# Layer norms, transformer layers and the cell in one block with shared buffers, shifted rows by halves

## What was changed

All that follows the second mixture of experts becomes one block. Each layer norm, layer and the cell gives back one function per engine, and these are called one after another. The buffers are allocated once, and so the zero paddings of V and kf are written once. A layer norm waits for each half of X by itself. A norm ahead of a transformer layer, and the last sum of a stack's first layer, write the shifted rows XS by halves of 256 tokens, as two operations of 64 features for each half; XN is written behind that (`keep`). High and low part of the shifted rows are made by halves from XS, by ScalarE and VectorE with all 128 features. The raw weights of the next layer and the second copy of the rotary tables are asked for behind the last swap. The split of the next weights, the order of two down products, fillers and the final store change too.

```diff
@@ layer norm ahead of a layer (norm_front)
-                dve.tensor_tensor(dst[:, piece[s]], ps[:, s, 0:W], rs[:, piece[s]], ALU.mult).then_inc(normed.sem, 1)
+            dve.tensor_tensor(XS[0:DH, half[s]], ps[0:DH, BANKS[s], 0:W], rs[0:DH, half[s]], ALU.mult)
+            hi = min(T, (s + 1) * W + 1)
+            dve.tensor_tensor(XS[DH:P, s * W + 1:hi], ps[DH:P, BANKS[s], 0:hi - s * W - 1], rs[DH:P, s * W:hi - 1],
+                              ALU.mult).then_inc(shifted.sem, 1)
...
@@ its VectorE part also splits piece 2 of the first layer's weights, GpSimd before
-            first.low(pool, (2,))
-                first.low(dve, (0, 1))
+            first.low(dve, (0, 1, 2))
@@ start of a layer
-                act.activation(hTh[DH:P, WIN + 1:], XR[DH:P, 0:T - 1], ACT.Copy).then_inc(shifted_b.sem, 1)
+                for s in range(HALVES):
+                    act.wait_ge(entry.shifted.sem, entry.shifted.at(s + 1))
+                    act.activation(hTh[:, half[s]], XS[:, half[s]], ACT.Copy).then_inc(front_high.sem, 1)
-                pool.memset(hTh[:, 0:WIN].bitcast(F32), 0.0)
-                pool.memset(hTl[:, 0:WIN].bitcast(F32), 0.0)
-                pool.memset(V[:, 0, :], 0.0)
-                pool.memset(kf[:, :, NT * WIN:(NT + 1) * WIN], 0.0).then_inc(padded.sem, 1)
-                pool.tensor_tensor(hTl[DH:P, WIN + 1:], XR[DH:P, 0:T - 1], hTh[DH:P, WIN + 1:].bitcast(F32),
-                                   ALU.subtract).then_inc(shift_low_b.sem, 1)
-                dve.tensor_copy(hTh[0:DH, WIN:], XR[0:DH, :]).then_inc(shifted.sem, 1)
-                dve.tensor_tensor(hTl[0:DH, WIN:], XR[0:DH, :], hTh[0:DH, WIN:].bitcast(F32),
-                                  ALU.subtract).then_inc(shift_low.sem, 1)
+                for s in range(HALVES):
+                    dve.wait_ge(front_high.sem, front_high.at(s + 1))
+                    dve.tensor_tensor(hTl[:, half[s]], XS[:, half[s]], hTh[:, half[s]].bitcast(F32),
+                                      ALU.subtract).then_inc(front_low.sem, 1)
+                entry.keep(dve)
+                dve.wait_ge(entry.kept.sem, entry.kept.at(HALVES))
-                keep_busy(pr, pe, TURN, 4)
@@ SyncE in a layer
-                if split is not None:
-                    split.load_next(sp)
                 ...
                 swap(3, 0)
+                if split is not None:
+                    split.load_next(sp)
+                    split.load_tables(sp, 1)
@@ ScalarE splits the next weights later, VectorE too
                 probs(0, 1)
-                next_high(0)
...
                 probs(3, 0)
+                next_high(0)
@@ end of a layer
                 down_high(2)
+                down_low(2)
                 plain_down(4)
                 down_low(3)
-                down_low(2)
                 plain_down(5)
...
                 multiply(4)
+                if layer == 0:
+                    shift_new(0)
                 multiply(5)
-                finish(0)
-                finish(1)
+                if layer == 0:
+                    shift_new(1)
+                else:
+                    finish(0)
+                    finish(1)
+                def shift_new(s):
+                    dve.wait_ge(dn.sem, dn.at(s + 1))
+                    dve.scalar_tensor_tensor(out=XS[0:DH, half[s]], in0=ps[0:DH, NORMED[s], W:2 * W], scalar=b2[0:DH],
+                                             in1=XR[0:DH, half[s]], op0=ALU.add, op1=ALU.add)
+                    hi = min(T, (s + 1) * W + 1)
+                    dve.scalar_tensor_tensor(out=XS[DH:P, s * W + 1:hi], in0=ps[DH:P, NORMED[s], W:W + hi - s * W - 1],
+                                             scalar=b2[DH:P], in1=XR[DH:P, s * W:hi - 1], op0=ALU.add,
+                                             op1=ALU.add).then_inc(new_shifted.sem, 1)
@@ cell
-                keep_busy(pr, pe, BETA[0], 3)
+                keep_busy(pr, pe, V[0], 1)
@@ the kernel
-        attention("f3", split)
-            layer_norm_phase(pr, "n4", X, XN, load=lambda sp: load_cell(pr, sp, cell))
-            cell_phase(pr, "c4")
-        attention("f5", None)
+        buf = LayerBuffers(pr, ctx)
+        norm_a, _, entry = norm_front(pr, buf, X, None, True, split)
+        layer_a, _, entry = layer_phase(pr, buf, 0, True, split, entry)
+        layer_b, done, _ = layer_phase(pr, buf, 1, True, None, entry)
+        norm_c, normed, _ = norm_front(pr, buf, X, done, False)
+        cell_run, done = cell_phase(pr, buf, normed)
+        norm_d, _, entry = norm_front(pr, buf, X, done, True)
+        layer_d, _, entry = layer_phase(pr, buf, 0, False, None, entry)
+        layer_e, done, _ = layer_phase(pr, buf, 1, False, None, entry)
         with nc.Block() as block:
...
-                sp.dma_start(out, X[:, :]).then_inc(stored, 16)
+                for s in range(2):
+                    c = slice(s * T // 2, (s + 1) * T // 2)
+                    sp.wait_ge(done.sem, done.at(s + 1))
+                    sp.dma_start(out[:, c], X[:, c]).then_inc(stored, 16)
```

More of the change, by code:

```diff
@@ L1 @@
 from contextlib import ExitStack
+from dataclasses import dataclass
 import concourse.bass as bass
@@ L1326, in cell_phase @@
     piece = [slice(s * W, (s + 1) * W) for s in range(PIECES)]
-    with ExitStack() as ctx:
-        def sb(name):
-            return pr.sb(name + tag, [P, T], ctx=ctx)
+    if True:
         def part(name):
             return pr.cell_w[:, CELL_PACK[name][0]:CELL_PACK[name][1]]
-        gate, xp, alpha, beta, v = sb("cell_gate"), sb("cell_xp"), sb("cell_alpha"), sb("cell_beta"), sb("cell_v")
-        bv, h, hsq, hgate, co = sb("cell_bv"), sb("cell_h"), sb("cell_h_squared"), sb("cell_h_gate"), sb("cell_out")
+        gate, xp, alpha, beta = (buf.qf[:, k, :] for k in range(4))
+        v, bv, h, hsq = (buf.oT[:, k, :] for k in range(4))
+        hgate, co = (buf.PT[:, 4 * k:4 * k + 4, :].rearrange("p w q -> p (w q)") for k in range(2))
         proj = pr.step("projected", PIECES)
@@ L1353, in cell_phase, with tensor @@
         IN, BETA, V, ALPHA = (0, 1), (2, 3), (4, 5), (6, 7)
-        with nc.Block() as block:
-            @block.tensor
-            def _(pe):
+        if True:
+            def tensor(pe):
                 pe.wait_ge(pr.cell_in, 16)
                 for s in range(PIECES):
+                    pe.wait_ge(ready.sem, ready.at(s + 1))
                     pe.matmul(ps[:, IN[s], 0:W], lhsT=part("w_in"), rhs=XN[:, piece[s]], start=True,
@@ L1398, in _, with vector @@
                 act.preload_act_table_set(LOG_EXP)
-            @block.vector
-            def _(dve):
+            def vector(dve):
                 def recurrence(s):
@@ L1460, in load, with load_tables @@
     def load(self, sp):
+        self.load_tables(sp, 0)
+    def load_tables(self, sp, layer):
         pr = self.pr
-        for layer in range(2):
-            sp.dma_start(pr.rot[:, layer, :, :].rearrange("p c t -> p (c t)"), pr.tables).then_inc(pr.tables_in[layer], 16)
+        sp.dma_start(pr.rot[:, layer, :, :].rearrange("p c t -> p (c t)"), pr.tables).then_inc(pr.tables_in[layer], 16)
     def load_next(self, sp):
@@ L1495, in next_low, with __init__, sb, pad @@
         engine.wait_ge(self.next_split.sem, self.next_split.at(pieces[-1] + 1))
-def layer_phase(pr, tag, layer, first, split):
+@dataclass
+class Engines:
+    tensor: object
+    scalar: object
+    vector: object
+    sync: object = None
+    gpsimd: object = None
+@dataclass
+class Entry:
+    shifted: object
+    kept: object
+    keep: object
+class LayerBuffers:
+    def __init__(self, pr, ctx):
+        def sb(name, shape, dt=F32):
+            return pr.sb(name, shape, dt, ctx)
+        C, TAIL, W = len(HB), 2 * len(HB) - 2, T // 2
+        self.XS = sb("shifted", [P, T])
+        self.hTh, self.hTl = sb("hTh", [P, T], F32R), sb("hTl", [P, T], F32R)
+        self.sq = sb("sq_", [P, 2, T])
+        self.rot_a, self.rot_b, self.rot_c = (sb(name, [P, ROT_RING, T]) for name in ("rot_a", "rot_b", "rot_c"))
+        self.qf = sb("qf", [P, PAIRS, T])
+        self.kn = sb("kn", [P, PAIRS, T])
+        self.kf = sb("kf", [P, PAIRS, 2 * (NT + 1) * WIN])
+        self.cr, self.cq = sb("cr", [P, PAIRS * NW]), sb("cq", [P, PAIRS * NW])
+        self.V = sb("V", [P, NW, HEADS * DH])
+        self.mx = sb("mx", [P, NW])
+        self.nb, self.sm, self.rsm = sb("nb", [P, 2, NW]), sb("sm", [P, 2, NW]), sb("rsm", [P, 2, NW])
+        self.Pr = sb("Pr", [P, 2, NW, P])
+        self.PT = sb("PT", [P, NW, P])
+        self.oT = sb("oT", [P, PAIRS, T])
+        self.xh, self.xl = sb("fxh", [P, T], F32R), sb("fxl", [P, T], F32R)
+        self.hm = sb("hm", [P, 2 * C, W])
+        self.hh, self.hl = sb("fhh", [P, TAIL, W], F32R), sb("fhl", [P, TAIL, W], F32R)
+        self.padded = pr.step("f_padded", 2)
+    def pad(self, engine):
+        engine.memset(self.V[:, 0, :], 0.0).then_inc(self.padded.sem, 1)
```

(160 more changed lines are left out.)

92 lines of the change are left out of this document (31 added, 61 removed).

## The computation

```python
def _layer(x, wqkv, qs, ksc, wo, lg, lb, w1, b1, w2, b2):   # transformer layer, twice per stack
    h = shift_token(x)                    # features 64..127 come from the token before
    q, k, v = split(h @ wqkv)             # 8 heads of 64
    q = l2norm(q) * qs; k = l2norm(k) * ksc
    q, k = rotary_xpos(q, k)
    o = local_attention(q, k, v)          # windows of 64, each looks at itself and the one before
    x = x + o @ wo
    h = layernorm(shift_token(x)) * lg + lb
    a, g = split(h @ w1 + b1)
    return x + (a * gelu(g)) @ w2 + b2

def cell(x, ...):
    xp = silu(x @ W_in.T)
    alpha, beta, v = sigmoid(xp @ W_alpha.T + b), sigmoid(xp @ W_beta.T + b), tanh(xp @ W_v.T + b)
    h_t = alpha_t * h_(t-1) + beta_t * v_t
    return (h * silu(h)) @ W_out.T
```

## Baseline

| what | before |
|---|---|
| median of 3 runs | 645.89 us (645.86 to 646.35) |
| time of the profiled execution | 647.28 us |
| its span, slowest core (core 6) | 645.5 us |
| spans of the 8 cores | 639.6 to 645.5 us |
| granted TensorE clock of the cores | 0.976 to 0.984 |
| PE busy | 584.6 us, 91% |
| DVE busy | 502.9 us, 78% |
| ACT busy | 430.6 us, 67% |
| POOL busy | 374.1 us, 58% |

### Its profile

The page is one execution under the profiler, slowest core; times in us unless marked ns, Lnnn a source line. Parts: engine busy times, 40 slices in busy tenths (PEclk is TensorE's granted clock), DMA queues, the critical chain, the costliest instruction groups (busy, mean ns, idle before and its releaser), DMA issues. The chain is left out here.

```text
span 645.5 us, 10017 instructions; the slowest of 8 cores (639.6 to 645.5 us)
## 1 busy us (share of the span) xinstructions
PE 584.6 (91%) x3176; PEld 373.1 (58%) x3176; DVE 502.9 (78%) x804; ACT 430.6 (67%) x1047; POOL 374.1 (58%) x347
## 2 busy tenths in 40 slices
PE   8899999999899989979999997799879979898897
PEld 4667778533333333457777864467557635665575
DVE  2899888689995999579888877687786447866874
ACT  4658877587627865276678854597486656775775
POOL 1679999269943898056999953621550215405513
PEclk9999999999999999999999998789899999899989
DMA  8960000100000000010000007300230003201300
GB/s 207 286 212 1 1 2 0 46 0 1 1 0 0 2 0 0 21 64 1 2 2 1 1 19 254 105 26 2 81 108 3 21 1 115 75 2 57 115 19 18
DMA packets 11525, 30.13 MB, mean 47 GB/s; under 512 B 2512, under 2 KB 3024, under 8 KB 10064
## 3 DMA queue, kind: packets, MB, share of 16 engines
q1 hardware_dynamic: 11328, 29.42, 14.9%
q10 hardware_dynamic: 144, 0.07, 0.0%
HBM read 17.15 MB, written 0.26 MB: 27 GB/s over the span
## 5 line engine op out<-in xcount | busy, mean ns | idle before, releaser
L664 POOL TENSOR_TENSOR hlm<-hm,hhm 128x512 fp32r<-128x512 f32 x88 | 120.5, 1372 | 9.1 <-ACT hhm L573 8.4
L463 PE MATMUL banks<-xhm,wghm 128*128 128x512 f32 x184 | 75.0, 408 | 6.9 <-DVE gum L317 3.5
L562 ACT ACTIVATE sgm<-banks 128x512 f32<-128x512 f32 x92 | 54.8, 596 | 39.5 <-PE banks L467 39.0
L1160 POOL TENSOR_TENSOR dBu_mamba<-dtu_mamba,Bs_mamba 128x1024 f32<-128x1024 f32 x30 | 70.2, 2355 | 6.3 <-ACT Bs_mamba L997 3.2
L467 PE MATMUL banks<-xlm,wghm 128*128 128x512 f32 x184 | 73.7, 401 | 0.0
L464 PE MATMUL banks<-xhm,wglm 128*128 128x512 f32 x184 | 73.1, 397 | 0.0
L1204 DVE TENSOR_TENSOR_SCAN hs_mamba<-banks,dBu_mamba 128x1024 f32<-128x1024 f32 x32 | 72.2, 2278 | 0.2
L317 DVE TENSOR_TENSOR gum<-banks,sgm 128x512 f32<-128x512 f32 x88 | 60.2, 686 | 15.0 <-ACT sgm L562 14.1
L325 DVE TENSOR_TENSOR hm<-banks,gum 128x512 f32<-128x512 f32 x88 | 59.3, 681 | 6.9 <-POOL hlm L664 5.3
L902 PE MATMUL banks<-ffn_raw,ident 128*128 128x512 f32 x128 | 62.9, 617 | 1.0 <-DVE ffn_raw L1218 1.0
L573 ACT ACTIVATE hhm<-hm 128x512 fp32r<-128x512 f32 x88 | 55.1, 626 | 12.7 <-DVE hm L325 12.3
(11 more groups left out here) (271 smaller groups left out, 1449.9 us busy)
## 6 DMA issues: line engine op xcount, KB each, us to landing
rot_cf<-rot_bf SPq DMA_DIRECT2D x64, 128.0 KB, 2.0
expert_raw<-in_experts SPq DMA_DIRECT2D x7, 1152.0 KB, 15.4
Vf<-Vf SPq DMA_DIRECT2D x28, 128.0 KB, 2.3
ffn_raw<-in_ffn SPq DMA_DIRECT2D x2, 1301.0 KB, 7.5
rot<-in_consts SPq DMA_DIRECT2D x2, 1024.0 KB, 8.0
mamba_w<-in_mamba SPq DMA_DIRECT2D x2, 696.0 KB, 14.7
ffn_vec<-in_ffn SPq DMA_DIRECT2D x2, 389.5 KB, 24.0
expert_raw<-in_experts SPq DMA_DIRECT2D x2, 192.0 KB, 4.5
```

What stands on the lines that cost most here:

```text
L463: pe.matmul(ps[:, bank, :], lhsT=wgh[:, s, at:at + P], rhs=xh[:, :], start=True, stop=False)
L562: act.activation(sg[:, q % 2, :], ps[:, 2 + q % 2, :], ACT.Silu).then_inc(silu.sem, 1)
L664: pool.tensor_tensor(hl[:, j % RING, :], h[:, j % HRING, :], hh[:, j % RING, :].bitcast(F32), ALU.subtract).then_inc(low.sem, 1)
L1160: pool.tensor_tensor(dBu[:, slot, :, :], dtu[:, :, :], Bs[:, slot, :].unsqueeze(1).to_broadcast([P, HALF, T]), ALU.mult).then_inc(driven.s ...
```

## Measured

New time over old: 0.9843, so faster.

| what | before | after |
|---|---|---|
| median | 645.88 us (645.51 to 646.35, 4 runs) | 635.31 us (635.07 to 637.31, 4 runs) |
| time of the profiled execution | 647.28 us | 635.07 us |
| its span, slowest core | 645.5 us | 633.1 us |
| spans of the 8 cores | 639.6 to 645.5 us | 627.5 to 633.1 us |
| granted TensorE clock of the cores | 0.976 to 0.984 | 0.981 to 0.995 |

The ratio after to before is 0.9843, 95% interval 0.9825 to 0.986: faster by 10.6 us. In some executions the cores of one die run at a lower clock and take longer; ratios here compare the others alone, medians are of all.

What follows compares the result with a forecast made beforehand. Bound by chains across engines, not one busy engine, where the change acts; 4 + 0.8 + 2.4 + 1.3 + 1.7 + 0.8 = 11.0 us, less half a microsecond for fillers, gave 635.4 us, range 630.5 to 640.5.

Steps and rivals of the forecast that it cites:

- the load ahead of the first exchange (swap) of rows cost 4 us: First layer of the first stack: with the weights' load behind the row swaps, an estimated 4 us go.
- The clock as the rival cause: First stack's first layer, follow-up rival: later weight split and unfallen clock gave the gain, load's place under 1 us; no chance given.
- that 3.4 of the 7.4 us between the first stack's first layer and its twin in the second stack would stay: First layers of both stacks: some 3.4 us of their difference are scaling rotary tables and splitting weights, and stay.
- The inner layer starts, 0.4 us each: Two inner layer starts: 0.4 us each, since the sum's first half delays the last gate product by about 1 us.
- The norms, the cell and their meetings, 1.3 + 2.4 + 1.7 us: First stack's norm 1.3 us; second stack's norm with the meeting after the cell 2.4; other meetings and earlier table load 1.7.
- the last two terms: Norm ahead of stack two with the meeting after the cell, 2.4 us; other meetings left, cell's table load earlier, 1.7 us.
- The store by halves, 0.8 us: Final store at the kernel's end: writing it by halves gives 0.8 us.
- half a microsecond for fillers: Whole kernel: half a microsecond taken off the summed gain for fillers dropped.
- The other side, VectorE late and TensorE's clock falling at every layer start: Layer starts: four layers lose 2 us each, swaps gain little, time about 649 us; chance of slower 0.03.

## Looking back

### Why the prediction was right, and where its terms missed

The kernel went from 645.88 to 635.31 us, ratio 0.9843 (0.9825 to 0.986); 635.4 us was forecast. The main cause is that the small exchanges of rows at the start of the first transformer layer no longer stand behind a load of 1301 KB: GpSimd's first rotation, which needs the exchanged rows, started 8.5 us behind VectorE's first product with the rotary table before and 3.5 us after (medians of eight cores). In the other three layers, where no load stood ahead, it is 3.4 to 3.5 us in both kernels. Next to it come the meetings of all engines that are gone, and the starts of layers by halves.

**The prediction held that the load ahead of the first exchange (swap) of rows cost 4 us.** With this load and the second copy of the rotary table (1024 KB) asked for early again, and nothing else undone, the kernel took 641.25 us, ratio 0.991 against 0.9843: some 4.3 us. In the traces GpSimd waits 7.9 us (7.3 to 9.6 by core) for its first swapped rows with the load ahead and 4.2 us with it behind, and the layer, from its first rotation (VectorE's first product with the rotary table) to its first residual sum, takes 42.9 against 39.1 us. The Trainium skill says in "DMA: Bandwidth & Descriptors", section "Queues, rings and completion order", that each DMA engine takes the descriptors of a ring in the ring's order; the traces agree, as the first swap of 128 KB issued behind the load had its reader start 5.8 to 8.2 us after its issue in the kernel before, and 2.7 us on every core after. Whether it is this order or the shared bandwidth that holds the swap back is not separated, as no run asked for the load on another queue. In the kernel before, the moved loads, with the split of the next weights moved too, gave 3.9 us by the ratio.

**The clock as the rival cause.** With the load ahead, TensorE's clock also fell to 1.2 GHz for a part of the time between 395 and 410 us, during or behind that wait, on all cores. With 14 fillers more, six of eight cores kept the full clock there, but the layer took 42.7 us against 42.9 without them; from GpSimd's first rotation to the residual sum it gained 0.8 us. So the wait is the cause, and the clock a small part. The Trainium skill's "TensorE: Matmul & The Clock Gate", section "HAM oscillation — how this bites in real kernels", tells that waits for DMAs bring the clock down; the run with the load ahead agrees (granted clock 0.66 to 0.89 in those 15 us, 1.00 in the kernel after), and here the delay of the data was the larger cost.

**The step that missed in size: that 3.4 of the 7.4 us between the first stack's first layer and its twin in the second stack would stay, for scaling the tables and splitting weights.** From the write that ends the norm to the one that ends the layer, the first layer takes 62.7 us before and 57.6 after, its twin 55.7 and 55.9 (medians of eight cores): 1.7 us stay of 7.0, 1.1 of them ahead of the first rotation. From first rotation to first residual sum it was 44.4 against 38.1 us and is 39.1 against 38.5, so only 0.6 us stay in that stretch; most of the work fits into gaps. So the layer gained 5.3 us there where 4 were counted, and nearly all of it (5.1 us) lies in the wait: behind GpSimd's first rotation that stretch takes 35.7 us in both kernels. The row of the 9.2 us wait could have given this size, set against the same wait in the twin: 8.5 against 3.4 us behind VectorE's first product makes 5.1 us. With the loads ahead again 3.7 us of it came back; why not all was not isolated.

The kernel before with the loads and the split moved had a stretch at 1.2 GHz between 395 and 410 us on six of eight cores that cost them up to about 2.5 us, and on the two others the layer took 39.2 and 39.4 us. The kernel after has no such stretch on any core between 395 and 410 us; what keeps its clock up is not shown.

**The inner layer starts, 0.4 us each.** Measured: 0.6 us each, from a layer's residual sum to the next one's first rotation (18.5 to 17.9, and 17.9 to 17.3 us). The reason given for the small number held: the first half of the sum, ahead of the last gate product on VectorE, delays it by 1 us. With these two swapped the same stretches fell to 16.8 and 16.3 us and the kernel took 633.26 us.

**The norms, the cell and their meetings, 1.3 + 2.4 + 1.7 us.** Measured 0.9 us at the first norm, and 3.7 us from the first stack's last residual sum to the second stack's first rotation, for the 4.1 that the last two terms promise. With a block for each part again the kernel took 643.17 us and these two stretches grew by 0.6 and 2.7 us; with both halves of the shifted rows waited for before either is split they grew by 0.6 each, and the kernel took 641.5 us.

**The store by halves, 0.8 us.** The end comes 2.4 us after the last sum in place of 3.3, so 0.9 us (core 6; by the medians 2.2 in place of 3.1). The halves alone do not give this: with a block for each part again, and the store still by halves, it was 3.3 to 3.4 us. So the gain needs the meeting ahead of the store to be gone.

**The sum.** 11.0 us less half a microsecond for fillers, which no run measured by itself. The terms measured in the profiled pair are 5.3 + 0.6 + 0.6 + 0.9 + 3.7 + 0.9 = 12.0 us, which agrees with the 12.2 us between these two executions; the medians lie 10.6 us apart. So the close hit of the time, 635.31 against 635.4 us, is in part luck: terms too large at the norms (5.4 us counted, 4.6 measured) stood against terms too small in the first layer and at the inner starts (4.8 counted, 6.5 measured), and the profiled pair lies 1.6 us further apart than the medians.

**The other side, VectorE late and TensorE's clock falling at every layer start.** It did not come. The cores' granted clock was 0.976 to 0.984 before and is 0.981 to 0.995 after, and no start became longer.

The parts are not additive. Load ahead, separate blocks and joined halves cost 4.3, 6.8 and 3.7 us by themselves (ratio differences times 646 us), 14.8 in all for a gain of 10.6. Meetings and halves cover the same moments. The kernels with separate blocks and with joined halves also took 40.1 and 40.2 us for the last layer against 38.0, with more time at 1.2 GHz; that the clock alone did this is not shown.

### What to carry to other kernels

A large load on the queue that carries small exchanges should be asked for behind them, if its data is wanted only later: look for an engine that waits on a small DMA several times longer than such DMAs take elsewhere, and take the difference for the gain (here 8.5 against 3.4 us behind the product that feeds it). When two equal layers differ in time, don't set the whole of their extra work against the difference; much of it may run in gaps. And where a half of a result is made early, see whether the engine that makes it then holds up the work that the other half needs.

### What the runs showed that was not expected

A stretch at the lower clock costs very different amounts by its place. In the kernel after, core 3 is granted 0.66 of the clock between 413 and 418 us, where core 0 has full clock; core 0 reaches the first residual sum 47.1 and core 3 47.4 us behind the experts' end. In the second layer core 3 is at 0.66 between 471 and 476 us and core 0 is not, and by that layer's residual sum their distance has grown from 0.3 to 2.4 us (104.1 and 106.5).

Cores that run the same instructions with no traffic between them end 5.6 us apart (627.5 to 633.1 us). They already differ by 3.0 us at the experts' end (their last sum starts at 380.0 to 382.9 us), and from the end of that sum to their last instruction they take 245.1 to 252.0 us. That a change of some tenths of a microsecond anywhere ahead may move such a stretch onto the critical work or off it fits these numbers, but no run shows it by itself.
